# A decoder layer's last stage: more of the sum on TensorE, epsilon as the root's bias, some blocks on VectorE

## The chip, the cores and the metric

One core of a Trainium2 chip. Times are device microseconds of one execution. A measurement is the median of several executions; the profile is of one of them, and its times count from its first instruction. Engines: PE is TensorE, PEld its weight loads, DVE is VectorE, ACT is ScalarE, POOL is GpSimd, SP is the engine that issues most transfers.

## What is computed

The reference is one decoder layer on 32 sequences of 128 tokens with 128 features: a state-space mixer, cross attention and a mixture of 8 experts of which each token takes two, each followed by a residual and a layer norm without scale.

```python
x = _layernorm(x + _L0_attn_ref(x, ...))
x = _layernorm(x + _L0_xattn_ref(x, ctx_1024, ctx_1024, ...))
x = _layernorm(x + _L0_ffn_ref(x, ...))      # 8 experts, top 2

def _layernorm(x, axis=-1, eps=1e-05):
    m = jnp.mean(x, axis=axis, keepdims=True)
    v = jnp.var(x, axis=axis, keepdims=True)
    return (x - m) / jnp.sqrt(v + eps)
```

The stage that matters here is the last line's addition and layer norm, on 4096 tokens.

## The kernel before

The kernel is written by hand, engine by engine: each engine has its own program in order, and semaphores join them. After the mixer and attention, tokens are sent to expert slots, and 71 tiles of 128 slots go through the experts. For each, PE does the products of `gate_up` (L1036) and `down` (L1044), and DVE's `scale_out` (L1665) makes an output row that already holds its weight and half of the residual. POOL then writes the rows with an indirect DMA to the DRAM tensor `parts` (L674), two rows for each token.

The last stage adds these two rows for each token and normalises. It works on 8 groups of 512 tokens (`NG = NB // 4`); partition s holds 4 tokens of a group, the blocks b = 0 to 3, each of 128 features. Every group has buffers of its own (`NQ = NG`), so no group waits for another's buffer. Its parts:

- SP waits until all writes of `parts` have landed, then issues 16 loads, two of 256 KB for each group, into `y_in` (L532, semaphore `f_ld`). After them it waits for each group's `f_n` and stores the group, 256 KB (L538).
- PE adds blocks 0 and 1. It multiplies the identity with the first and then the second part and accumulates both in `bank[g]` (L1053), two products of 256 columns a group. In the trace a product of 32-bit data is two records, so a group has four. The last one raises `f_pe`.
- DVE adds blocks 2 and 3 in SBUF into `fin` (`add_parts`, L1672). `moments` takes the statistics of the four blocks (L1679), `moments_end` the mean and variance of each (L1686) and adds epsilon (L1689, `f_ve`). `shift` takes the reciprocal of the root (L1695) and makes the shift, minus the mean times that (L1697).
- ACT takes the root (`rstd`, L1307) and normalises the four blocks with a scale and a bias for each partition (`normalise_out`, L1314), the last of which raises `f_n`.

The order on DVE is written out: `add_parts(0)`, and then for each g `moments(g)`, `add_parts(g + 1)`, `moments_end(g)`, `shift(g - 1)`. On ACT it is `rstd(g)`, `normalise_out(g - 1)`. So a group's root waits behind the normalisation of the group two before it, and its normalisation behind the root of the next.

Two instructions of DVE that depend on each other are joined by a semaphore (`f_mom` from statistics to aggregates and to the epsilon add, `f_rc` from reciprocal to shift). The function `summed(g, b)` says where a block's sum lies, in PSUM or in `fin`. `eps_pool` is a constant tile that holds epsilon; an earlier stage uses it too.

Of the kernel before, what the change touches and what calls it, by code (L numbers as in the profile page):

```python
# [27 lines left out]
ALU = mybir.AluOpType  # L28
ACT = mybir.ActivationFunctionType
AX_X = mybir.AxisListType.X  # L30
P = 128
EPS = 1e-5
# [13 lines left out]
def build(nc, t, out):  # L46

    NB, S, D = t["x"].shape
    DI = t["L0_attn_W_out"].shape[0]
    NH = t["L0_attn_D"].shape[0]  # L50
    TAPS, _, CC = t["L0_attn_conv_w"].shape
    NS = (CC - DI) // 2
    NPAIR = NB // 2
# [8 lines left out]
    with ExitStack() as ctx:  # L62
        own = [ctx]

        def sb(name, shape, dt=F32):
            return own[-1].enter_context(nc.sbuf_tensor(name, shape, dt))

        def sem(name):
            return ctx.enter_context(nc.semaphore(name))
# [4 lines left out]
        bank = [ctx.enter_context(nc.psum_tensor(f"bank{i}", [P, 512], F32)) for i in range(8)]  # L74


        ident = sb("ident", [P, P])
        x_nat = sb("x_nat", [P, NB, D])
        minus_half = sb("minus_half", [P, 2])
        eps_pool = sb("eps_pool", [P, 2])  # L80
# [11 lines left out]
        TOPK = 2  # L92
# [154 lines left out]
        NG = NB // 4  # L247
        NQ = NG
        y_in = [sb(f"y_in{q}", [P, TOPK, 4, D]) for q in range(NQ)]
        fin = [sb(f"fin{q}", [P, 2, D]) for q in range(NQ)]  # L250
        f_st = [sb(f"f_st{q}", [P, 4, 6]) for q in range(NQ)]
        f_mv = [sb(f"f_mv{q}", [P, 4, 2]) for q in range(NQ)]
        f_ve = [sb(f"f_ve{q}", [P, 4]) for q in range(NQ)]
        f_r = [sb(f"f_r{q}", [P, 4]) for q in range(NQ)]
        f_s = [sb(f"f_s{q}", [P, 4]) for q in range(NQ)]
        f_b = [sb(f"f_b{q}", [P, 4]) for q in range(NQ)]
        f_o = [sb(f"f_o{q}", [P, 4, D]) for q in range(NQ)]
# [47 lines left out]
        m_sg, m_hid, m_o, m_y, m_half = (sem(n) for n in ("m_sg", "m_hid", "m_o", "m_y", "m_half"))  # L305
        p_sc = [sem(f"parts_scattered{q}") for q in range(DEPTH)]
        assert NQ == NB // 4
        f_mom, f_pe, f_rc = sem("f_moments"), sem("f_summed_by_pe"), sem("f_inverted")
        f_c, f_v, f_rr, f_bb, f_n, f_w = sem("f_summed"), sem("f_v"), sem("f_rr"), sem("f_bb"), sem("f_n"), sem("f_written")

        block = ctx.enter_context(nc.Block())
# [80 lines left out]

        def summed(g, b):

            return bank[g][:, b * D:(b + 1) * D] if b < 2 else fin[g % NQ][:, b - 2, :]

        @block.sync
        def _(sp):
# [101 lines left out]
            def find_places(i, q, turn):  # L500
                if q == 0:
                    for table, most, to in ((tile_col, (NE - 1) * F, cols), (tile_row, PAD_ROW + (NE - 1) * P, rows_at)):
                        _, got = nc.values_load_multi_w_load_instructions(
                            table[0:1, bass.ds(i, DEPTH)], engines=[mybir.EngineType.SP], min_val=0, max_val=most,
                            skip_runtime_bounds_check_because="the table holds columns and rows of tiles in these bounds")
                        for k in range(DEPTH):
                            to[k] = got[k]
                    if isinstance(i, int) and i == 0:
                        for k in range(3):
                            sp.wait_ge(wn_taken[k], NE)  # L510
# [24 lines left out]
                load_y(g)  # L535
            for g in range(NG):
                sp.wait_ge(f_n, g + 1)
                sp.dma_start(out_rows[:, g, :, :], f_o[g % NQ][:, :, :]).then_inc(f_w, 16)  # L538
            sp.wait_ge(f_w, 16 * NG)

# [145 lines left out]
        def _(pe):  # L686
# [8 lines left out]
            for g in range(NB // 4):  # L695
# [4 lines left out]
                for k in range(4):  # L700
                    last = pe.transpose(bank[g % 2][:, k * P:(k + 1) * P], x_nat[:, 4 * g + k, :], ident[:, :])
# [8 lines left out]
            for k, name in enumerate(("wq", "wk", "wv", "wo")):  # L710
                last = pe.transpose(bank[4][:, k * P:(k + 1) * P], wx_nat[name][:, :], ident[:, :])
# [309 lines left out]
            def find_cols(i, q, turn):  # L1021
                if q % 2 == 0:
                    first = i - 1 if not isinstance(i, int) or i else 0
                    number = 2 if not isinstance(i, int) or i else 1
                    _, got = nc.values_load_multi_w_load_instructions(
                        tile_col[0:1, bass.ds(first, number)], engines=[mybir.EngineType.PE], min_val=0, max_val=(NE - 1) * F,
                        skip_runtime_bounds_check_because="the table holds min(expert, NE - 1) * F")
                    for k in range(number):
                        cols[k - number + 2] = got[k]
# [17 lines left out]
            tiles(pe, (turn_tile, 1), (gate_up, 0), (find_cols, 0), (down, -1))  # L1047


            for g in range(NG):  # L1050
                pe.wait_ge(f_ld[g % NQ], 16 + 32)
                for k in range(TOPK):
                    last = pe.matmul(bank[g][:, 0:2 * D], ident[:, :], y_in[g % NQ][:, k, 0:2, :], start=(k == 0), stop=(k == TOPK - 1))  # L1053
                last.then_inc(f_pe, 1)

        @block.scalar
        def _(act):
# [246 lines left out]
            def rstd(g):  # L1304

                act.wait_ge(f_v, g + 1)
                nc.scalar.activation(f_s[g % NQ][:, :], f_ve[g % NQ][:, :], ACT.Sqrt).then_inc(f_rr, 1)  # L1307

            def normalise_out(g):

                q = g % NQ
                act.wait_ge(f_bb, g + 1)
                for b in range(4):
                    last = nc.scalar.activation(f_o[q][:, b, :], summed(g, b), ACT.Identity, bias=f_b[q][:, b:b + 1],  # L1314
                                                scale=f_r[q][:, b:b + 1])
                last.then_inc(f_n, 1)
            for g in range(NG):
                rstd(g)
                if g:
                    normalise_out(g - 1)  # L1320
            normalise_out(NG - 1)

        @block.vector
        def _(dve):
# [344 lines left out]
            def add_parts(g):  # L1669
                q = g % NQ  # L1670
                dve.wait_ge(f_ld[q], 16 + 32)
                nc.vector.tensor_tensor(fin[q][:, :, :], y_in[q][:, 0, 2:4, :], y_in[q][:, 1, 2:4, :], ALU.add).then_inc(f_c, 1)  # L1672

            def moments(g):
                q = g % NQ
                dve.wait_ge(f_c, g + 1)
                dve.wait_ge(f_pe, g + 1)
                for b in range(4):
                    last = nc.vector.bn_stats(f_st[q][:, b, :], summed(g, b))  # L1679
                last.then_inc(f_mom, 1)  # L1680

            def moments_end(g):
                q = g % NQ
                dve.wait_ge(f_mom, 2 * g + 1)
                for b in range(4):
                    last = nc.vector.bn_aggr(f_mv[q][:, b, :], f_st[q][:, b, :])  # L1686
                last.then_inc(f_mom, 1)
                dve.wait_ge(f_mom, 2 * g + 2)
                nc.vector.tensor_scalar(f_ve[q][:, :], f_mv[q][:, :, 1], EPS, None, ALU.add).then_inc(f_v, 1)  # L1689

            def shift(g):

                q = g % NQ
                dve.wait_ge(f_rr, g + 1)
                nc.vector.reciprocal(f_r[q][:, :], f_s[q][:, :]).then_inc(f_rc, 1)  # L1695
                dve.wait_ge(f_rc, g + 1)
                nc.vector.scalar_tensor_tensor(out=f_b[q][:, :], in0=f_mv[q][:, :, 0], scalar=-1.0, in1=f_r[q][:, :],  # L1697
                                               op0=ALU.mult, op1=ALU.mult).then_inc(f_bb, 1)
            add_parts(0)
            for g in range(NG):  # L1700
                moments(g)
                if g + 1 < NG:
                    add_parts(g + 1)
                moments_end(g)
                if g:
                    shift(g - 1)
            shift(NG - 1)


# [23 lines left out]
```

## Time and profile before

| what | us |
|---|---|
| median of three runs | 701.91 |
| the three runs | 693.75, 701.91, 704.66 |
| the profiled execution (one of the three) | 704.66 |
| its span, first to last instruction | 702.9 |
| mean granted clock of PE, share of full speed | 0.944 |
| PE, DVE, ACT, POOL busy | 645.8, 426.4, 339.5, 276.6 |

The span is 1.8 us shorter than the execution's own time. A granted clock of 1.00 is 2.4 GHz, 0.50 is 1.2 GHz; a value between is the mean of a stretch in which it changed. In a timeline, neighbouring instructions of one kind are merged: the first number is the first one's start, the second reaches from there to the last one's end.

### The profile page before, as it was taken

The page shows a single profiled execution, that of the slowest core. Times are in us where ns is not written, and L with a number is a line of the kernel's source. Part 1 is how long each engine was busy: PE and PEld are TensorE (multiplying, and loading weights), DVE is VectorE, ACT ScalarE, POOL GpSimd, SP SyncE. Part 2 cuts the span into 40 slices and gives each one's busy share as a digit, 9 for nine tenths or more (in the row PEclk, how much of TensorE's full clock was granted, in tenths as well). Part 3 has the DMA queues.
Part 4 walks back from the last instruction along what each step waited for, and adds up shares of the span by engine and source line. Part 5 has one row for each costly group of instructions (what it writes and reads, how often), then busy time and mean ns, then how long its engine had stood idle before and what let it go on. Part 6 is the DMA issues. An engine that isn't in the chain of part 4 may idle for free.

```text
span 702.9 us, 21397 instructions
## 1 busy us (share of the span) xinstructions
PE 645.8 (92%) x7018; PEld 575.7 (82%) x7019; DVE 426.4 (61%) x1539; ACT 339.5 (48%) x900; POOL 276.6 (39%) x442
## 2 busy tenths in 40 slices
PE   7999999999597999999899999759999999999953
PEld 4999999999465777777677777659999999999941
DVE  5247777777754777778777786533444444444436
ACT  1355555555243655655565564553333333333417
POOL 8046666666300143322223332422434434444420
PEclk7599999999788999999999999889999999999977
DMA  7999992000686576777766651046767767767545
GB/s 217 195 204 210 199 202 55 0 0 0 145 204 145 139 175 163 189 173 170 172 159 172 170 139 36 29 153 211 233 229 235 245 228 238 240 229 235 183 163 211
DMA packets 136971, 117.66 MB, mean 167 GB/s; under 512 B 44396, under 2 KB 107636, under 8 KB 136932
## 3 DMA queue, kind: packets, MB, share of 16 engines
q1 hardware_dynamic: 130548, 107.83, 60.0%
q0 software_dynamic: 4320, 8.92, 4.3%
q10 hardware_dynamic: 2064, 0.40, 0.3%
q8 instruction: 23, 0.38, 0.2%
q14 instruction: 16, 0.13, 0.1%
HBM read 39.99 MB, written 37.50 MB: 110 GB/s over the span
## 4 chain that ended last, share of the span: by engine, by line
PE 72%; DMA 9%; SPq 6%; DVE 6%; issue 3%; ACT 3%; POOL 0%; ACTq 0%; DVEq 0%; POOLq 0%
PE bank L1036 18%; PE bank L1044 9%; PE bank L774 6%; DMA stack<-nm_T 4%; PE bank L755 3%; PE bank L895 2%; PE bank L856 2%; PE bank L879 2%; PE bank L859 2%; PE bank L882 2%; PE bank L899 2%; SPq L450 2%; PE bank L800 2%; PE bank L811 2%; DMA stack<-scr 2%
## 5 line engine op out<-in xcount | busy, mean ns | idle before, releaser
L1036 PE MATMUL bank<-xeT,w_now 128*128 128x128 f32 x1136 | 141.0, 278 | 0.0
L1036 PEld LDWEIGHTS bank<-xeT,w_now 128*128 128x128 f32 x1136 | 135.1, 195 | 0.0
L1495 DVE TENSOR_REDUCE mx<-bank 128x4 f32<-128x512 f32 x128 | 86.5, 686 | 49.4 <-PE bank L859 48.4
L1658 DVE TENSOR_TENSOR hid<-sg,bank 128x512 f32<-128x512 f32 x71 | 48.8, 688 | 97.2 <-PE bank L1036 95.8
L337 POOL TENSOR_TENSOR spare_pool<-minus_half 1x1 f32<-1x1 f32 x87 | 15.9, 183 | 213.3 <-DVE slot_i L1565 107.8
L1198 ACT ACTIVATE pT<-bank 128x512 f32<-128x512 f32 x128 | 72.3, 591 | 46.1 <-PE bank L882 45.9
L674 POOL DMA_INDIRECT parts<-y_out,part_i x71 | 69.8, 983 | 31.4 <-issue 30.2
L1044 PE MATMUL bank<-w_all,hid 128*128 x568 | 75.1, 275 | 0.7 <-DVE y_out L1665 0.7
L655 POOL DMA_INDIRECT slots<-row,slot_i x64 | 62.7, 980 | 19.5 <-issue 19.2
L1044 PEld LDWEIGHTS bank<-w_all,hid 128*128 128x128 f32 x568 | 69.1, 192 | 0.9 <-issue 0.9
L1291 ACT ACTIVATE xeT<-bank 128x128 f32<-128x128 f32 x71 | 19.7, 278 | 95.9 <-PE bank L1017 95.9
L856 PE MATMUL bank<-mask_q,ident_bf 128*128 128x512 bf16 x128 | 51.2, 400 | 9.1 <-DMA stack<-scr 9.0
L1298 ACT ACTIVATE sg<-bank 128x512 f32<-128x512 f32 x71 | 42.4, 597 | 32.0 <-PE bank L1036 32.0
L859 PEld LDWEIGHTS bank<-stack 72*128 72x128 bf16 x512 | 41.4, 101 | 18.4 <-issue 2.8
L879 PE MATMUL bank<-mask_k,ident_bf 128*128 128x512 bf16 x128 | 49.2, 384 | 4.2 <-DMA stack<-nm_T 4.2
L882 PEld LDWEIGHTS bank<-stack 74*128 74x128 bf16 x512 | 39.8, 98 | 15.8 <-issue 0.6
L859 PE MATMUL bank<-stack 72*128 72x128 bf16 x512 | 52.1, 226 | 0.0
L882 PE MATMUL bank<-stack 74*128 74x128 bf16 x512 | 49.9, 219 | 0.0
L605 POOL TENSOR_TENSOR ua<-upto,dt_parts 128x512 fp32r<-128x512 f32 x32 | 34.0, 1063 | 17.2 <-DVE dt_parts L1383 17.2
L774 PE MATMUL bank<-wconv_h,xh 128*128 128x256 f32 x128 | 38.7, 302 | 0.0
L774 PE MATMUL bank<-wconv_h,xl 128*128 128x256 f32 x128 | 36.0, 281 | 0.0
L774 PE MATMUL bank<-wconv_l,xh 128*128 128x256 f32 x128 | 36.0, 281 | 0.0
(258 smaller groups left out, 1499.6 us busy)
## 6 DMA issues: line engine op xcount, KB each, us to landing
w_now<-w_all SPq DMA_DIRECT2D x71, 512.0 KB, 3.3
stack<-scr SPq DMA_DIRECT2D x192, 96.0 KB
slots<-pad_rows SPq DMA_DIRECT2D x8, 2145.0 KB, 27.8
xs_in<-slots SPq DMA_DIRECT2D x71, 65.0 KB, 2.7
y_in<-parts SPq DMA_DIRECT2D x16, 256.0 KB, 5.2
scr<-qk_part SPq DMA_DIRECT2D x16, 192.0 KB
scr<-qk_part SPq DMA_DIRECT2D x32, 96.0 KB
x_nat<-in_x_dram SPq DMA_DIRECT2D x8, 256.0 KB, 7.4
```

Source lines behind the costliest of these rows:

```text
L655: nc.gpsimd.indirect_dma_start(out=slots, out_offset=bass.IndirectOffsetOnAxis(ap=slot_i[p][:, 2 * j + k:2 * j + k + 1], axis=0), in_=row[ ...
L674: nc.gpsimd.indirect_dma_start(out=parts, out_offset=bass.IndirectOffsetOnAxis(ap=part_i[q][:, 0:1], axis=0), in_=y_out[q][:, :], in_offse ...
L774: last = pe.matmul(o, xx[p][:, j, k:k + S], wt[:, k, 0:DI], start=False, stop=(k == TAPS - 1 and wt is wconv_l))
L856: pe.matmul(b[:, :], ident_bf[:, :], mask_q[:, :, :], start=True, stop=False)
L859: last = pe.matmul(b[:, q * P:(q + 1) * P], stack[p][0][0:KROWS, j, h, :], stack[p][1][0:KROWS, j, h, :], start=False, stop=(q == HG - 1))
L879: pe.matmul(b[:, :], ident_bf[:, :], mask_k[:, :, :], start=True, stop=False)
L882: last = pe.matmul(b[:, q * P:(q + 1) * P], stack[p][1][:, j, h, :], stack[p][0][:, j, h, :], start=False, stop=(q == HG - 1))
L1036: last = pe.matmul(b[:, c * P:(c + 1) * P], w_now[q][:, k, c * P:(c + 1) * P], xeT[q][:, :], start=True, stop=True)
L1044: last = pe.matmul(bank[4][:, 0:D], hid[q % 2][:, c * P:(c + 1) * P], mine[:, 0, c * P:(c + 1) * P], start=(c == 0), stop=(c == FC - 1))
L1198: nc.scalar.activation(pT[j][:, g, :], bank[4 + g % 2][:, :], ACT.Exp, scale=HD ** -0.5).then_inc(p_r, 1)
L1495: nc.vector.tensor_reduce(mx[j][:, HG * g:HG * g + HG], bank[2 + g % 2][:, :].rearrange("p (h k) -> p h k", h=HG), AX_X, ALU.max).then_inc ...
L1658: nc.vector.tensor_tensor(hid[q % 2][:, :], sg[q % 2][:, :], bank[2][:, :], ALU.mult).then_inc(m_hid, 1)
```

## The change

Ahead of the stage, behind the last `down` products, PE does six products of the identity with itself, each of 512 columns, into `bank[7]`, which nobody reads. PE adds blocks 0 to 2 (384 columns a product); DVE adds block 3 alone, and `fin` is one block. The variance goes to ACT as it is, and epsilon is the root's bias, a pointer to `eps_pool`; DVE's epsilon add, its semaphore steps and `f_ve` go, and the last aggregate raises `f_v`. In `shift` DVE waits on `f_v` as well. In groups 3, 5 and 7 block 3 is normalised by DVE, with a tensor_scalar right behind the shift; ACT then does three blocks there, and SP waits for both engines before the store.

```diff
-        fin = [sb(f"fin{q}", [P, 2, D]) for q in range(NQ)]
+        fin = [sb(f"fin{q}", [P, 1, D]) for q in range(NQ)]
...
+        by_dve = {3: (3,), 5: (3,), 7: (3,)}
...
-            return bank[g][:, b * D:(b + 1) * D] if b < 2 else fin[g % NQ][:, b - 2, :]
+            return bank[g][:, b * D:(b + 1) * D] if b < 3 else fin[g % NQ][:, 0, :]
...
                 sp.wait_ge(f_n, g + 1)
+                if g in by_dve:
+                    sp.wait_ge(f_nv, sorted(by_dve).index(g) + 1)
...
+            for _ in range(6):
+                pe.matmul(bank[7][:, :], ident[:, :], ident[:, None, :].to_broadcast([P, 4, P]), start=True, stop=True)
             for g in range(NG):
                 pe.wait_ge(f_ld[g % NQ], 16 + 32)
                 for k in range(TOPK):
-                    last = pe.matmul(bank[g][:, 0:2 * D], ident[:, :], y_in[g % NQ][:, k, 0:2, :], start=(k == 0), stop=(k == TOPK - 1))
+                    last = pe.matmul(bank[g][:, 0:3 * D], ident[:, :], y_in[g % NQ][:, k, 0:3, :], start=(k == 0), stop=(k == TOPK - 1))
...
-                nc.scalar.activation(f_s[g % NQ][:, :], f_ve[g % NQ][:, :], ACT.Sqrt).then_inc(f_rr, 1)
+                nc.scalar.activation(f_s[g % NQ][:, :], f_mv[g % NQ][:, :, 1], ACT.Sqrt, bias=eps_pool[:, 0:1]).then_inc(f_rr, 1)
...
-                for b in range(4):
+                for b in range(4 - len(by_dve.get(g, ()))):
...
-                nc.vector.tensor_tensor(fin[q][:, :, :], y_in[q][:, 0, 2:4, :], y_in[q][:, 1, 2:4, :], ALU.add).then_inc(f_c, 1)
+                nc.vector.tensor_tensor(fin[q][:, :, :], y_in[q][:, 0, 3:4, :], y_in[q][:, 1, 3:4, :], ALU.add).then_inc(f_c, 1)
...
-                dve.wait_ge(f_mom, 2 * g + 1)
+                dve.wait_ge(f_mom, g + 1)
                 for b in range(4):
                     last = nc.vector.bn_aggr(f_mv[q][:, b, :], f_st[q][:, b, :])
-                last.then_inc(f_mom, 1)
-                dve.wait_ge(f_mom, 2 * g + 2)
-                nc.vector.tensor_scalar(f_ve[q][:, :], f_mv[q][:, :, 1], EPS, None, ALU.add).then_inc(f_v, 1)
+                last.then_inc(f_v, 1)
...
                 dve.wait_ge(f_rr, g + 1)
+                dve.wait_ge(f_v, g + 1)
                 nc.vector.reciprocal(f_r[q][:, :], f_s[q][:, :]).then_inc(f_rc, 1)
...
+                if g in by_dve:
+                    dve.wait_ge(f_bb, g + 1)
+                    for b in by_dve[g]:
+                        last = nc.vector.tensor_scalar(f_o[q][:, b, :], summed(g, b), f_r[q][:, b:b + 1], f_b[q][:, b:b + 1],
+                                                       ALU.mult, ALU.add)
+                    last.then_inc(f_nv, 1)
```

## Rows read from the trace of the kernel before

**Rows 1.** The page: PE's granted clock in 40 slices, in tenths.

```profile
PEclk7599999999788999999999999889999999999977
```

**Rows 2.** Chain of waits, 655 us to the end: start, us, what.

```profile
668.87 1.79 PE bank L1036 x16
...
674.28 2.27 DMA parts<-y_out,part_i
...
682.14 2.09 PE bank L1053 x4
...
684.32 0.88 DVE f_st L1679 x4
```

**Rows 3.** Timeline, one DVE period: start, us, instruction, out<-in, count.

```profile
690.00 0.50 DVE L1679 BATCH_NORM_STATS2 f_st<-bank 128x6 f32<-128x128 f32 x2
...
690.80 0.41 DVE L1672 TENSOR_TENSOR fin<-y_in 128x256 f32<-128x256 f32 x1
...
691.12 0.37 DVE L1686 BATCH_NORM_AGGREGATE f_mv<-f_st 128x2 f32<-128x6 f32 x4
691.53 0.17 DVE L1689 TENSOR_SCALAR f_ve<-f_mv 128x4 f32<-128x4 f32 x1
691.61 0.17 DVE L1695 RECIPROCAL f_r<-f_s 128x4 f32<-128x4 f32 x1
...
691.81 0.16 DVE L1697 SCALAR_TENSOR_TENSOR f_b<-f_mv,f_r 128x4 f32<-128x4 f32 x1
691.89 0.49 DVE L1679 BATCH_NORM_STATS2 f_st<-bank 128x6 f32<-128x128 f32 x2
```

**Rows 4.** Timeline, ACT's first normalisation and its last groups.

```profile
686.33 0.81 ACT L1314 ACTIVATE f_o<-bank,f_b,f_r 128x128 f32<-128x128 f32 x2
...
695.79 0.81 ACT L1314 ACTIVATE f_o<-bank,f_b,f_r 128x128 f32<-128x128 f32 x2
...
697.48 0.81 ACT L1314 ACTIVATE f_o<-bank,f_b,f_r 128x128 f32<-128x128 f32 x2
...
699.63 0.88 ACT L1314 ACTIVATE f_o<-fin,f_b,f_r 128x128 f32<-128x128 f32 x2
```

**Rows 5.** Timeline, PE, with the idle time before and what ended it.

```profile
672.25 1.15 PE L1044 MATMUL bank<-w_all,hid 128*128 x8 [0.70 <-DVE y_out L1665]
...
679.93 7.62 PE L1053 MATMUL bank<-y_in,ident 128*128 128x256 f32 x20 [6.53 <-DMA y_in<-parts]
...
690.98 1.13 PE L1053 MATMUL bank<-y_in,ident 128*128 128x256 f32 x4 [0.19 <-DMA y_in<-parts]
```

**Rows 6.** By stage: busy PE, PEld, DVE, ACT, POOL, then clock, DMA, GB/s.

```profile
10.00:20.00 10.00, 10.00 (x43) 8.03 (x43) 7.16 (x10) 1.65 (x3) 7.39 (x15) 0.50 0.80 218
...
675.00:676.00 1.00, 0.00 (x0) 0.00 (x0) 0.00 (x0) 0.00 (x0) 0.26 (x1) 0.64 0.20 66
...
684.30:685.50 1.20, 1.20 (x4) 0.93 (x4) 1.18 (x6) 0.00 (x0) 0.00 (x0) 0.50 1.04 384
...
688.00:692.00 4.00, 3.28 (x12) 2.03 (x12) 3.83 (x26) 3.70 (x11) 0.00 (x0) 1.00 0.73 274
...
695.00:696.50 1.50, 0.00 (x0) 0.00 (x0) 1.43 (x11) 1.39 (x6) 0.00 (x0) 0.75 0.21 78
```

**Rows 7.** Groups by form: busy us, mean ns of one, idle before.

```profile
L1516 DVE TENSOR_TENSOR xr<-x_nat,bank 128x128 f32<-128x128 f32 x32 | 9.2, 286 | 2.5 <-PE bank L910 2.2
...
L1438 DVE TENSOR_SCALAR x_nat<-xr,mv,r_ln 128x128 f32<-128x128 f32 x20 | 6.0, 342 | 1.7 <-POOL r_ln L631 1.6
...
L1291 ACT ACTIVATE xeT<-bank 128x128 f32<-128x128 f32 x71 | 19.7, 278 | 95.9 <-PE bank L1017 95.9
...
L1314 ACT ACTIVATE f_o<-bank,f_b,f_r 128x128 f32<-128x128 f32 x16 | 6.4, 453 | 0.5
```

**Rows 8.** An earlier stage: PE's timeline, then the table by stage.

```profile
183.10 0.68 PE L811 MATMUL bank<-w_out,y_sb 128*128 128x128 f32 x4 [1.63 <-DVE ss_eps L1418]
...
183.00:184.00 1.00, 0.90 (x6) 0.80 (x6) 0.59 (x5) 0.98 (x4) 0.66 (x3) 0.88 0.67 201
```

More of the change, by code:

```diff
@@ L249, in build @@
         y_in = [sb(f"y_in{q}", [P, TOPK, 4, D]) for q in range(NQ)]
-        fin = [sb(f"fin{q}", [P, 2, D]) for q in range(NQ)]
+        fin = [sb(f"fin{q}", [P, 1, D]) for q in range(NQ)]
         f_st = [sb(f"f_st{q}", [P, 4, 6]) for q in range(NQ)]
         f_mv = [sb(f"f_mv{q}", [P, 4, 2]) for q in range(NQ)]
-        f_ve = [sb(f"f_ve{q}", [P, 4]) for q in range(NQ)]
         f_r = [sb(f"f_r{q}", [P, 4]) for q in range(NQ)]
@@ L307, in build @@
         assert NQ == NB // 4
-        f_mom, f_pe, f_rc = sem("f_moments"), sem("f_summed_by_pe"), sem("f_inverted")
+        f_mom, f_pe, f_rc, f_nv = sem("f_moments"), sem("f_summed_by_pe"), sem("f_inverted"), sem("f_normalised_by_dve")
+        by_dve = {3: (3,), 5: (3,), 7: (3,)}
         f_c, f_v, f_rr, f_bb, f_n, f_w = sem("f_summed"), sem("f_v"), sem("f_rr"), sem("f_bb"), sem("f_n"), sem("f_written")
```

## The prediction

> **What bounds the kernel now.** The page comes first: the granted clock is high nearly throughout and falls in the last two slices [rows 1]. The change touches only that end, so I left the totals and read the chain of waits from 655 us on. It goes through TensorE (PE) to the last indirect write of `parts`, issued at 674.28, whose landing SP awaits. Then come the loads of `y_in`, then PE's products for group 1, 682.14 to 684.23, then VectorE (DVE) from 684.32 [rows 2]. So 28 us of 702.9 are in play: no result here can be large.
>
> From 684.32 DVE never waits for data. One of its periods, in the timeline from 690.00 to the next group's start at 691.89, is 1.89 us without a hole [rows 3]. The starts within it are: statistics 0, `fin` add +0.80, aggregates +1.12, epsilon add +1.53, reciprocal +1.61, shift +1.81, next group +1.89. ScalarE (ACT) follows DVE until the end: its first normalisation starts at 686.33, its last ends at 699.63 + 0.88 = 700.51. Only in the last groups does it run at its own pace: from the start of group 5's four blocks at 695.79 to that of group 6's at 697.48 is 1.69 with the root inside [rows 4]. It has only some 0.2 us to spare per group beside DVE's 1.89, so a faster DVE will run into ACT.
>
> PE's clock, in the table by stage: it was 2.4 GHz until the last `down` products ended at 673.40, fell at about 675.3 (0.64 is the mean of 675 to 676), and was 1.2 GHz from group 0's products at 679.93 until 685.5, while PE multiplied nearly all the time. Among the products of groups 5 to 7 it was 2.4 GHz [rows 5, 6]. Group 1's four records took 2.09 us at the low clock [rows 2], a later group's 1.13 at the high one [rows 5].
>
> **The change part by part.**
>
> *Six identity products.* A product of 128 columns is two records of 0.112 us at the high clock (1.79 us for 16) [rows 2]. So six of 512 columns are 6 x 4 x 2 x 0.112 = 5.4 us, from 673.4 to about 678.8. PE has nothing else to do until 679.93, so they cost nothing, with a cover of 1.1 us. Without that cover (at the low clock they take 10.8 us, until 684.2) group 0 would start 4.3 us late; but where they begin the clock is high [rows 6]. Nobody waits for them. Their gain is that PE rests 1.1 us instead of 6.5 before group 0. The two falls of this stage came 1.9 and 3.6 us after PE's work ended (673.40 to 675.3, 692.11 to about 695.75) [rows 5, 6], so group 0 should start at the high clock. I assume that it then holds, as it did between the products of groups 5, 6 and 7 [rows 6].
>
> *Three blocks on PE.* Each of a group's four records grows by 128 columns, 0.112 us: 1.13 + 0.45 = 1.58 us at the high clock, and 2.09 + 0.90 = 2.99 at the low one. At the high clock group 1, loaded at 682.14, is summed at 683.72, and its statistics start 0.09 later as before (684.23 to 684.32 [rows 2]), at 683.81 instead of 684.32. The last loads come 1.32 us apart (1.13 of work and 0.19 of rest [rows 5]), so groups are summed ahead of DVE.
>
> *DVE's period.* The `fin` add halves: from 0.41 [rows 3] to the 0.286 of another 128-column add [rows 7], 0.12 saved. Block 2's statistic reads PSUM instead of SBUF: two from PSUM take 0.50, four of both kinds 0.80 until the next start [rows 3], so at most 0.05 more; I take nothing. The epsilon add goes. It stood at +1.53 because it waited for the end of the aggregates, and the reciprocal followed 0.08 later. The reciprocal's operands are long ready, so it can follow the fourth aggregate directly: four take 0.37 to the last one's end, and one instruction of this size 0.16 (the shift) [rows 3], so they start 0.07 apart and the reciprocal stands at +1.12 + 0.29. That saves 0.20; the bound is 0.08, if it has to wait as the epsilon add did. The added wait on `f_v` is for aggregates of the period before and holds nothing. Period: 1.89 - 0.12 - 0.20 = 1.57.
>
> *Epsilon as bias.* The trace has no root with a bias pointer. A normalisation with two pointers takes 453 ns from PSUM, a copy of the same size without one 278 [rows 7]; so one pointer is about 0.09, and the bounds are 0 and 0.18. I take 0.09: ACT's four-block cycle is 1.69 + 0.09 = 1.78.
>
> *Blocks on DVE.* In groups 3, 5 and 7 ACT is spared one normalisation, 0.38 (eight take 3.03, 697.48 to 700.51 [rows 4]): 1.40 a cycle. DVE gains a tensor_scalar with two pointers on 128 columns, 0.34 in the layer norm, at the least the 0.286 of the plain add [rows 7]. It waits for the shift's end, 0.20 after its start, as the shift does for the reciprocal's. The next group starts 0.08 before the end of the instruction ahead, so the period grows by 0.20 + 0.26 - 0.08 = 0.38, in the periods that hold the shifts of groups 3 and 5. Queued behind it on DVE are the next statistics. SP's added wait holds that group's store and, behind it, later stores; but the DVE block ends before ACT's three, so it is met.
>
> *The sum.* Group 1's statistics start at 683.81. ACT's first normalisation came 2.01 after that (686.33 - 684.32), now 2.01 - 0.32 = 1.69: 685.50. From here ACT is the bound: groups 0, 1, 2, 4 at 1.78 (7.12), 3 and 5 at 1.40 (2.80), which puts group 6 at 695.42. DVE comes to group 7 at 683.81 + 6 x 1.57 + 2 x 0.38 = 693.99, and there offers group 6's shift after 0.80 + 0.29 + 0.20 + 0.16 + 0.04 (statistics, aggregates, reciprocal, shift, hand-over): 695.48. So group 6 starts there: the two engines arrive almost together. Seven blocks take 3.03 - 0.38 = 2.65: ACT ends at 698.2 instead of 700.51, and the last store follows as before. Gain 2.3 us. If the reciprocal saves only 0.08, DVE is 7 x 0.12 = 0.8 later and the gain is 1.5. If the root's bias is free, DVE bounds and the gain stays 2.3; at 0.18 ACT is 6 x 0.09 = 0.5 later, gain 1.8.
>
> Stores will start about 0.8 us sooner, while loads still run. A store is 256 KB, half a group's load, so among them it can delay group 7's sum by some 0.7 us: 690.98 + 0.7 + 1.58 = 693.3, still ahead of DVE's 693.99. That cover is 0.7 us.
>
> The profiled execution is the slowest of three, 704.66 (702.9 span and 1.8 around it): 702.4 after. On the median, 701.91 - 2.3 = 699.6.
>
> **The rivals.**
>
> *The clock falls after group 0.* PE then does rest 1.1, work 1.6, rest 0.6 until group 1's data. For it: in an earlier stage the clock fell at about 183.8, in the middle of PE's work, after a rest of 1.63 us that itself followed work [rows 8]. Against it: no rest here is as long. Price: group 1 takes 2.99, its statistics start at 685.22 and not 683.81, all later work shifts by 1.41; gain 0.9, 701.0. PE then works without pause, as it did when the clock came back after 685.5 [rows 6], so later groups are summed in time. [...]
>
> *The products do not hold the clock at all* (the change doesn't do what it says). Group 0 is summed at 682.9 and group 1, since three blocks need 12 x 0.224 = 2.69 a group at the low clock, at 685.6. Gain 0.4 to 0.5, 701.5. The fall at 675.3, 1.9 us after work, speaks for it only if the products don't count as work.
>
> *Slower: PE at the low clock for the whole stage.* Then 2.69 a group is more than ACT's 1.78 and PE becomes the bound: group 7 summed at 679.93 + 2.99 + 7 x 2.69 = 701.75. After that come statistics and group 6's shift (1.5) and seven normalisations (2.65): ACT ends at 706.0, 5.5 later, 707.4. For it: from 10 to 20 us PE was busy all the time at 0.50 [rows 6]. Against: in this very stage the clock came back after 5.6 us of products. It decides from the point where the clock is still low at group 4.
>
> **How the numbers follow.** The clock holds: 0.45. It falls after group 0: 0.35. No effect on it: 0.08. Low throughout: 0.05. Something outside the stage or unseen: 0.07. Forecast 699.6. The three runs of before lie 10.9 us apart, far more than any case moves, and the change touches nothing of where that comes from. So the range goes from the fastest run less the full gain, 693.75 - 2.3 = 691.5, to the slowest less the small one, 704.66 - 0.9 = 703.8. Within this lie the first three cases with their bounds; the slow one is left out. Two per cent, about what a measurement of this kernel tells from no change, is 14 us: half the stage. Faster by that 0.03, same 0.95, slower 0.02, both ends from runs that differ elsewhere.
>
> **What would show it.** Right: clock 1.00 from 673 through group 0, and group 1 summed near 683.7 with about 1.6 for its four records. DVE periods near 1.57 with ACT gapless from the first normalisation to the last, and the stage from the last landing of `parts` to the end 2.3 us shorter. Wrong: a clock of 0.50 within groups 1 to 3, products at 0.45 us or more a record, DVE waiting for PE after group 1, or the reciprocal waiting 0.1 us behind the aggregates. The forecast fails too if ACT's root takes over 0.4, or if stores push a `y_in` load past DVE.

## The result and the profile after

| | before | after |
|---|---|---|
| median of 20 runs each, us | 699.53 | 694.81 |
| lowest, highest | 693.50, 705.89 | 689.59, 704.03 |
| profiled execution, its span | 704.66, 702.9 | 701.98, 700.2 |

The ratio is 0.9938, with an interval of 0.9909 to 0.9967: a little faster, by 4.3 us, and within 2%. It is taken over the runs within 1.5% of the fastest of their kernel, and so is not the ratio of these medians. The forecast was a gain of 2.3 us. A second timing of the same kernel gave 0.9954, 0.9919 to 0.9988.

These totals are coarse for a stage of 28 us. The sharper measure is the stage alone, from the start of the last indirect write to `parts` (674.28 before [rows 2], 673.71 after) to the end of the span. From the unrounded spans, here and below, it is 28.7 us before (28.66 in the expectations) and 26.5 after. ACT's last end lies 26.23 and 24.08 after that write. So the stage gained 2.1 to 2.2 us. All distances "after the last write" below are counted so.

The timeline of the stage after (start, us, engine and line, instruction, out<-in, count, and in brackets the idle time before and what ended it):

```profile
672.67 5.32 PE L1053 MATMUL bank<-ident 128*128 128x512 f32 x12
...
673.71 0.98 POOL L676 DMA_INDIRECT parts<-y_out,part_i  x1 [0.16 <-issue]
...
679.44 1.56 PE L1057 MATMUL bank<-y_in,ident 128*128 128x384 f32 x4 [1.46 <-DMA y_in<-parts]
...
681.65 2.89 PE L1057 MATMUL bank<-y_in,ident 128*128 128x384 f32 x8 [0.65 <-DMA y_in<-parts]
...
683.31 0.69 DVE L1683 BATCH_NORM_STATS2 f_st<-bank 128x6 f32<-128x128 f32 x3 [0.84 <-PE bank L1057]
...
684.85 0.69 DVE L1683 BATCH_NORM_STATS2 f_st<-bank 128x6 f32<-128x128 f32 x3
684.97 1.15 ACT L1318 ACTIVATE f_o<-bank,f_b,f_r 128x128 f32<-128x128 f32 x3
...
685.66 0.28 DVE L1676 TENSOR_TENSOR fin<-y_in 128x128 f32<-128x128 f32 x1
685.85 0.37 DVE L1690 BATCH_NORM_AGGREGATE f_mv<-f_st 128x2 f32<-128x6 f32 x4
...
686.14 0.14 DVE L1698 RECIPROCAL f_r<-f_s 128x4 f32<-128x4 f32 x1
686.32 0.16 DVE L1700 SCALAR_TENSOR_TENSOR f_b<-f_mv,f_r 128x4 f32<-128x4 f32 x1
686.39 0.69 DVE L1683 BATCH_NORM_STATS2 f_st<-bank 128x6 f32<-128x128 f32 x3
686.40 0.29 ACT L1311 ACTIVATE f_s<-f_mv,eps_pool 128x4 f32<-128x4 f32 x1
...
686.57 5.58 PE L1057 MATMUL bank<-y_in,ident 128*128 128x384 f32 x16 [0.29 <-DMA y_in<-parts]
686.59 1.15 ACT L1318 ACTIVATE f_o<-bank,f_b,f_r 128x128 f32<-128x128 f32 x3
...
688.24 0.69 DVE L1683 BATCH_NORM_STATS2 f_st<-bank 128x6 f32<-128x128 f32 x3 [0.22 <-PE bank L1057]
...
689.90 0.35 DVE L1705 TENSOR_SCALAR f_o<-fin,f_r,f_b 128x128 f32<-128x128 f32 x1
690.16 0.69 DVE L1683 BATCH_NORM_STATS2 f_st<-bank 128x6 f32<-128x128 f32 x3
...
691.56 0.30 ACT L1311 ACTIVATE f_s<-f_mv,eps_pool 128x4 f32<-128x4 f32 x1 [0.51 <-DVE f_mv L1690]
...
694.95 0.30 ACT L1311 ACTIVATE f_s<-f_mv,eps_pool 128x4 f32<-128x4 f32 x1 [0.36 <-DVE f_mv L1690]
...
695.21 1.15 ACT L1318 ACTIVATE f_o<-bank,f_b,f_r 128x128 f32<-128x128 f32 x3
...
696.64 1.15 ACT L1318 ACTIVATE f_o<-bank,f_b,f_r 128x128 f32<-128x128 f32 x3
```

Read it in five places. The six products fill PE from 672.67 to 677.99, and it rests 1.46 before group 0. A group's four records take 1.56, for three blocks (before, two blocks took 2.09 at the low clock [rows 2]). DVE's period from 684.85 to 686.39 is 1.54, against 1.89 [rows 3]: the add at +0.81, aggregates +1.00, reciprocal +1.29, shift +1.47. With a moved block it is 1.92 (688.24 to 690.16). At group 4 DVE waits 0.22 for PE, which waited for that group's load (686.57). And ACT's two brackets of idle time at the end, 0.51 ahead of group 5's root and 0.36 ahead of group 7's, name DVE: ACT is not the bound there. Its cycle without waiting is 1.62 (684.97 to 686.59), and it keeps that pace without idle time until DVE's wait at group 4.

The clock in the table by stage (busy PE, PEld, DVE, ACT, POOL, then granted clock, DMA, GB/s), where before it was 0.50 [rows 6]:

```profile
678.00:680.00 2.00, 0.56 (x2) 0.43 (x3) 0.29 (x1) 0.00 (x0) 0.00 (x0) 1.00 1.02 328
...
681.00:682.00 1.00, 0.35 (x1) 0.30 (x2) 0.89 (x5) 0.00 (x0) 0.00 (x0) 1.00 1.09 381
...
694.00:696.00 2.00, 0.00 (x0) 0.00 (x0) 1.75 (x12) 1.64 (x6) 0.00 (x0) 0.78 0.64 236
```

It is 1.00 through both rests and falls only near 695, after the last sums.

### The profile page after: what moved, and what is told of

Same layout as the page of the kernel before. It is cut to its first block, busy times and chain, and to the rows that moved or that the text cites. A ratio compares the mean times of both kernels' runs of the same rounds, so it can differ in the third digit from the quotient of the medians.

```text
span 700.2 us, 21424 instructions
## 1 busy us (share of the span) xinstructions
PE 652.1 (93%) x7030; PEld 576.7 (82%) x7031; DVE 425.1 (61%) x1534; ACT 338.4 (48%) x897; POOL 276.6 (40%) x442
## 4 chain that ended last, share of the span: by engine, by line
PE 72%; DMA 10%; SPq 6%; DVE 6%; issue 3%; ACT 2%; POOL 0%; ACTq 0%; DVEq 0%; POOLq 0%
PE bank L1038 18%; PE bank L1046 9%; PE bank L776 7%; PE bank L757 3%; DMA stack<-scr 3%; DMA stack<-nm_T 3%; PE bank L858 2%; PE bank L861 2%; SPq L450 2%; PE bank L881 2%; PE bank L897 2%; PE bank L884 2%; SPq L440 2%; PE bank L802 2%; PE bank L813 2%
```

## The experiments

All but the last two are one profiled execution each. As the part before the stage differs from run to run by several us, they are compared by the stage.

**What the products are worth.** Without them:

```diff
-            for _ in range(6):
-                pe.matmul(bank[7][:, :], ident[:, :], ident[:, None, :].to_broadcast([P, 4, P]), start=True, stop=True)
```

> The changed kernel without the six products ahead of the stage. Measured by the stage, from the start of the last indirect write to the end of the span: 28.66 us before, 26.49 with the change. Theory (the products keep the clock high): the clock is low for groups 0 and 1, group 1's statistics start some 11.3 us after that write instead of 9.60, stage 28.2 (27.8 to 28.4). Rival (the loads set the pace and PE's clock costs nothing): stage 26.4 to 26.8.

Measured: stage 28.0 us, group 1's statistics 11.44 after the last write instead of 9.60. DVE's timeline, then the table by stage of this kernel:

```profile
674.95 0.69 DVE L1681 BATCH_NORM_STATS2 f_st<-bank 128x6 f32<-128x128 f32 x3 [2.76 <-PE bank L1055]
...
677.46 0.69 DVE L1681 BATCH_NORM_STATS2 f_st<-bank 128x6 f32<-128x128 f32 x3 [1.14 <-PE bank L1055]
```

```profile
671.00:674.00 3.00, 2.08 (x3) 1.17 (x4) 0.29 (x1) 0.00 (x0) 0.00 (x0) 0.50 0.98 305
674.00:677.00 3.00, 3.00 (x6) 1.51 (x5) 1.37 (x9) 0.30 (x1) 0.00 (x0) 0.50 1.01 380
677.00:679.00 2.00, 2.00 (x7) 1.14 (x6) 1.50 (x11) 0.13 (x1) 0.00 (x0) 0.96 1.05 395
```

DVE waits 2.76 and 1.14 us for PE at the low clock. So 1.5 of the change's 2.1 us hang on the products, and the loads don't hide PE. The rest of the change keeps 0.6.

**The products alone**, on the kernel before (the same two lines added).

> The kernel before with the six products added and nothing else. Theory: group 1 is summed 0.96 us sooner at the high clock (1.13 instead of 2.09), DVE's periods stay at 1.89, stage 27.7 instead of 28.66. Rival (the loads of later groups take the gain back, as one did with the change): stage 28.4 to 28.7. Second rival (the clock falls after group 0): group 1's products take 2.09 again, 28.6.

Measured: 29.3 us, 0.7 longer than before. PE's timeline and the table by stage:

```profile
678.18 1.13 PE L1055 MATMUL bank<-y_in,ident 128*128 128x256 f32 x4 [1.54 <-DMA y_in<-parts]
680.90 9.19 PE L1055 MATMUL bank<-y_in,ident 128*128 128x256 f32 x28 [1.59 <-DMA y_in<-parts]
```

```profile
679.00:680.00 1.00, 0.31 (x2) 0.00 (x0) 0.59 (x3) 0.00 (x0) 0.00 (x0) 0.90 0.96 363
...
681.00:686.00 5.00, 5.00 (x12) 3.97 (x13) 3.62 (x23) 1.32 (x5) 0.00 (x0) 0.50 1.04 383
```

Group 0 runs at the high clock (1.13), but the clock falls near 679.8, in the rest behind it, and group 1 runs at the low one: the second rival of this run. Nothing of the products' gain is left at group 1: its statistics start 2.18 after its load, as they did before. The stage is even longer, and outside all three ranges, because that load landed 8.54 after the last write, 0.7 later than before.

**A product in that rest**, to test that the rest let the clock fall:

```diff
                 last.then_inc(f_pe, 1)
+                if g == 0:
+                    pe.matmul(bank[7][:, :], ident[:, :], ident[:, None, :].to_broadcast([P, 4, P]), start=True, stop=True)
```

> The kernel before with the six products and one more right behind group 0's sums; without that one the clock fell 2 us after them, and group 1's statistics started 2.18 us after its load instead of 1.22. Theory (the rest behind group 0 let the clock fall): the clock stays at 1.00 until after group 7, group 1's load to statistics 1.2 to 1.3, the distance from there to ACT's last end 16.2 as in the kernel before. Rival (the clock falls by chance, whatever PE does there): it is 0.50 within groups 1 to 4 again, 2.1 to 2.2.

Measured: clock 1.00 until after group 7, group 1's load to statistics 1.24, from there to ACT's last end 16.28, stage 28.1. PE's timeline and the table by stage:

```profile
675.25 1.02 PE L1058 MATMUL bank<-ident 128*128 128x512 f32 x2
676.63 1.13 PE L1055 MATMUL bank<-y_in,ident 128*128 128x256 f32 x4 [0.36 <-DMA y_in<-parts]
```

```profile
677.00:682.00 5.00, 3.02 (x12) 1.69 (x10) 4.47 (x32) 2.32 (x8) 0.00 (x0) 1.00 1.03 381
```

That is what the theory expects. It is one execution of each.

**Two blocks on PE**, with everything else of the change (`fin`, `summed`, PE's product and the add back to before).

> The changed kernel with PE adding two blocks and DVE two again. To be free of the load's chance, two distances: from group 1's load to its statistics 1.66 us with the change, and from its statistics to ACT's last end 14.48. Theory (DVE bounds): 1.22 for the first, as PE's records are shorter, and 14.48 + 6 x 0.13 = 15.26 for the second; both together 0.3 more, so the third block on PE is worth only that. Rival (ACT bounds): the second stays 14.5, and the third block is a loss of 0.44.

Measured: load to statistics 2.18 and not 1.22, from there to ACT's last end 15.00, stage 28.0. DVE's period is 1.67, as the theory has it. The second distance came 0.26 below the theory's 15.26: the 14.48 holds 0.30 that DVE lost at group 4 with the change (1.84 from group 3's statistics to group 4's), and here it lost nothing. The first distance missed, because here too the clock fell behind group 0:

```profile
672.00:673.00 1.00, 0.38 (x2) 0.00 (x0) 0.51 (x3) 0.00 (x0) 0.00 (x0) 1.00 0.94 291
673.00:676.00 3.00, 2.19 (x5) 1.84 (x6) 1.10 (x8) 0.30 (x1) 0.00 (x0) 0.54 0.97 356
```

So both kernels with the six products, two blocks on PE and nothing between the groups lost the clock there, after work of 1.13 us and a rest of 1.43 and 1.59. The kernels with three blocks kept it, after work of 1.56: in five profiles with rests of 0.65 to 1.26, and in two (below) with hardly any. Ahead of group 0, behind 5.3 us of products, rests of up to 1.61 (two queues, below) did not make it fall, so the length of the rest does not decide by itself. Whether behind group 0 the longer work or the shorter rest decides, these runs don't separate.

**ACT or DVE as the bound.** First all blocks back on ACT:

```diff
-        by_dve = {3: (3,), 5: (3,), 7: (3,)}
+        by_dve = {}
```

> The changed kernel with all blocks normalised by ACT. The prediction took ACT as the bound, 1.78 a cycle; in the profile after it takes 1.60 and waits for DVE. Theory now (DVE bounds, 1.54 plus 0.38 with a moved block): DVE gets 2 x 0.38 sooner to the last group, ACT has one block more at the end, so the three moved blocks are worth nothing, stage 26.3 to 26.7. Rival (the prediction's: ACT bounds): three blocks more on ACT, 3 x 0.38, stage 27.4 to 27.7.

Measured: stage 27.1, outside both ranges, since group 1's load landed at 8.60 and not at 7.94. Free of that, from group 1's statistics to ACT's last end it is 14.45, with the change 14.48. So the three moved blocks are worth nothing. ACT's timeline there (roots, each with the first of the blocks behind it), with DVE's last aggregates:

```profile
686.80 0.29 ACT L1311 ACTIVATE f_s<-f_mv,eps_pool 128x4 f32<-128x4 f32 x1
...
686.99 1.15 ACT L1318 ACTIVATE f_o<-bank,f_b,f_r 128x128 f32<-128x128 f32 x3
...
688.40 0.30 ACT L1311 ACTIVATE f_s<-f_mv,eps_pool 128x4 f32<-128x4 f32 x1
688.59 1.17 ACT L1318 ACTIVATE f_o<-bank,f_b,f_r 128x128 f32<-128x128 f32 x3
...
689.26 0.38 DVE L1690 BATCH_NORM_AGGREGATE f_mv<-f_st 128x2 f32<-128x6 f32 x4
...
690.00 0.32 ACT L1311 ACTIVATE f_s<-f_mv,eps_pool 128x4 f32<-128x4 f32 x1
```

Four blocks and a root take 1.60 (686.99 to 688.59), without idle time, with the epsilon pointer in them. At this pace, against DVE's 1.54, ACT is a little behind in this run: group 7's root (690.00) starts 0.36 after the aggregates that it needs have ended (689.64). So with every block on ACT it is ACT that sets the end, by about 0.3, and with the moved blocks it is DVE. The two are nearly equal, and the end is the same.

Then the epsilon add back on DVE (`f_ve`, its wait and the root's input as before; the wait on `f_v` in `shift` goes):

> The changed kernel with the epsilon add back on DVE and the root without a bias pointer. Theory (DVE bounds): periods of 1.74 instead of 1.54; less the 0.2 that DVE waited for PE at group 4, the last group's statistics start 0.9 later, stage 27.4. Rival (ACT bounds): DVE's 0.2 is hidden, the root is 0.09 shorter, stage 26.3 to 26.6.

Measured: stage 28.0; group 1's load 0.2 later than with the change; from its statistics to ACT's last end 15.73 instead of 14.48.

```profile
676.65 0.70 DVE L1684 BATCH_NORM_STATS2 f_st<-bank 128x6 f32<-128x128 f32 x3
...
678.33 0.16 DVE L1702 SCALAR_TENSOR_TENSOR f_b<-f_mv,f_r 128x4 f32<-128x4 f32 x1
678.41 0.69 DVE L1684 BATCH_NORM_STATS2 f_st<-bank 128x6 f32<-128x128 f32 x3
...
678.53 1.15 ACT L1319 ACTIVATE f_o<-bank,f_b,f_r 128x128 f32<-128x128 f32 x3
```

DVE's period is 1.76 to 1.77 (676.65 to 678.41), some 0.03 more than the theory had, and the normalisation of each group up to the sixth starts 0.04 after the shift that it needs, as at 678.53. So the add is worth 1.25 us of stage, more than the 0.9 expected: DVE bounds, and ACT follows it.

**Block 3 of group 6 on DVE too** (`6: (3,)` added to `by_dve`):

> The changed kernel with block 3 of group 6 on DVE too, so that ACT has six blocks behind the last group's root and not seven. Theory: one block less at the end, 0.37; from group 1's statistics to ACT's last end 14.1 instead of 14.48. Rival (the extra instruction delays the shift of group 7 that ACT then waits for): 14.4 to 14.6.

Measured: 14.05, stage 26.4. A block moved from the tail is worth 0.4, as the theory has it. If group 7's block is worth as much, then those of groups 3 and 5 cost about 0.4 together, since all three came to nothing; no run moves the tail's blocks alone.

**Loads from two queues.** ACT waits for the four scatter semaphores and issues the second parts:

```diff
             for g in range(NG):
-                load_y(g)
+                sp.dma_start(y_in[g % NQ][:, 0, :, :], by_token[:, 0, g, :, :]).then_inc(f_ld[g % NQ], 16)
...
             nc.scalar.preload_act_table_set("sqrt_and_others")
+            for q in range(DEPTH):
+                act.wait_ge(p_sc[q], 16 * len(range(q, NTILE, DEPTH)))
+            for g in range(NG):
+                act.dma_start(y_in[g % NQ][:, 1, :, :], by_token[:, 1, g, :, :]).then_inc(f_ld[g % NQ], 16)
```

> The changed kernel with the loads of the second parts issued by ACT, behind the same four waits as SP's, so that two queues issue 8 loads each instead of one queue 16 at 0.47 us each. Theory (the first groups' loads are late because they are issued one behind the other): group 1's load lands 0.5 to 0.9 sooner, 7.0 to 7.4 us after the last indirect write and not 7.9 to 8.6, stage 25.6 to 26.0 instead of 26.49. Rival (the DMA engines are full in any case): landings and stage as with the change, 26.4 to 27.2.

Measured: group 1's load at 7.22 after the last write (670.97) at the latest, stage 25.7. In its timeline the issues end after 4 us instead of 8, and PE goes from group 0 to group 1 without a rest:

```profile
673.38 3.86 SPq L530 DMA_DIRECT2D y_in<-parts  x8
673.39 3.98 ACTq L1306 DMA_DIRECT2D y_in<-parts  x8
...
676.85 2.89 PE L1052 MATMUL bank<-y_in,ident 128*128 128x384 f32 x8 [1.61 <-DMA y_in<-parts]
```

**The change timed again, and both improvements together** (group 6 and two queues).

> The changed kernel once more, timed anew. The stage is 2.1 us shorter in the profile, the first timing gave a ratio of 0.9938, 4.3 us. Theory (the change gains in its stage alone): 0.997, 2.1 us, with an interval that reaches 0.994; stage 26.4 to 27.1 as the load of group 1 falls. Rival (something outside the stage gains too): 0.994 again, with an interval that leaves 0.997 out.

> The changed kernel with both things that helped: the second parts' loads issued by ACT, and block 3 of group 6 on DVE. Theory (they lie at the two ends of the stage and add): 25.63 - 0.4 = 25.2 from the last indirect write to the end, 3.4 less than before; ratio 0.995. Rival (with the first groups sooner DVE meets the loads of later groups): 25.6, ratio 0.9955. The two times can't be told apart, the stages can.

Measured: the change again 0.9954 (0.9919 to 0.9988), stage 26.6, the last write at 676.78 of its profile. Its interval holds 0.997, the theory's value, and does not rule out 0.994. The combination 1.000 (0.9959 to 1.0041), stage 25.7, the rival's figure: from group 1's statistics (8.90) DVE comes to group 2 before that group's load (9.31) is summed, and waits 0.5. So the stage of the combination is 0.8 us shorter than the change's and 3.0 shorter than before's, no shorter than with two queues alone, but its time shows no gain over the kernel before, and it is not shown to beat either.

What lies outside the stage stays open. The stage explains a ratio of 0.997. The first timing's interval just leaves that out, the second's holds it; 0.9957, the combination's stage gain, lies just outside the low end of its interval. Up to the last write all these kernels do the same work, apart from the first of the products and where buffers lie, and yet it falls anywhere between 665.1 and 676.8 us in their profiles. Much of this spread arises in the first 50 us, by PE's clock. From 20 to 30 us PE is busy all the time in both of these profiles, the first of before, the second of the combination:

```profile
20.00:30.00 10.00, 10.00 (x49) 9.41 (x47) 0.07 (x1) 2.99 (x7) 0.00 (x0) 0.50 1.21 206
```

```profile
20.00:30.00 10.00, 10.00 (x88) 9.54 (x88) 3.83 (x16) 4.76 (x11) 0.00 (x0) 1.00 1.21 189
```

At 0.50 it gets through 49 records and at 1.00 through 88, and the same instruction of DVE (the one that writes `b_sb`) starts at 51.78 and at 44.86. Six of the twelve profiles are low there and six high, kernels built on before and kernels built on the change on either side; what decides between them is not shown. Differences of 1 to 2 us between totals can't be laid to the change.

## Why the prediction was right, and where not

**The products.** Right in cost and in effect: 5.32 us (5.4 forecast), no one waits for them, group 0 starts at the high clock, and without them the stage is 28.0 (a gain of 0.4 to 0.5 was forecast for that case, 0.6 measured).

**The clock behind group 0.** The forecast took the hold, with the fall as a rival at 0.35. It held with the change, also when profiled again. But the rival is real: it happened in both kernels with two blocks. The Trainium skill's page "TensorE: Matmul & The Clock Gate", section "Loop structure matters more than you think", warns that with a long wait for a transfer ahead of every product PE goes cold. The runs with two blocks show such a fall ahead of group 1, in rests of only 1.43 and 1.59, and there was none with the change, whose products wait for their loads too. That the third block makes PE's work longer there was counted as a cost alone; it may also help to keep the clock.

**Group 1's statistics.** 0.51 sooner was forecast, 0.44 came, 10.04 to 9.60 after the last write; the load landed 0.08 later.

**DVE's period.** 1.57 and 1.95 forecast, 1.54 and 1.92 measured. The reciprocal did follow the aggregates directly, at +1.29 against +1.61 [rows 3], and the epsilon add proved worth 1.25 us.

**ACT as the bound: the step that failed.** "ACT's four-block cycle is 1.69 + 0.09 = 1.78" and "From here ACT is the bound" were wrong: the cycle is 1.60 to 1.62. The 0.09 was right, as the root did go from 0.20 to 0.30. The 1.69 was not ACT's own pace. In the trace of before, the start at 697.48 that ends this distance [rows 4] has two instructions ahead of it:

```profile
697.26 0.20 ACT L1307 ACTIVATE f_s<-f_ve 128x4 f32<-128x4 f32 x1
697.28 0.16 DVE L1697 SCALAR_TENSOR_TENSOR f_b<-f_mv,f_r 128x4 f32<-128x4 f32 x1
```

The shift ends at 697.44, and the normalisation starts 0.04 later, the same hand-over as behind every shift that ACT waits for. ACT's root ended only at 697.46. Where ACT waits for nothing, the normalisation starts 0.10 before the root's end (after: 686.59, against 686.40 + 0.29 = 686.69), which would have been 697.36. So some 0.12 of the 1.69 was a wait for DVE, and ACT's own cycle before was about 1.57. With 0.09 for the bias, and 0.04 less for the block that moved from SBUF to PSUM (two from PSUM take 0.81, two from SBUF 0.88 [rows 4]), this gives the measured 1.62. The 1.57 is worked out, as no run has the old root without this wait. Beside a DVE of 1.54, ACT then falls behind by only 0.07 a group, and the blocks of groups 3 and 5, taken from it, cost DVE what they save ACT: in the change DVE bounds from group 4 on, and the sign that the forecast named, ACT gapless to its last block, did not come (it waits 0.51 and 0.36). That the forecast came out near is in part luck: it had both engines arrive together at group 6, so that either bound gives about the same end, and it had said that DVE bounds, with the same gain, if the bias is free.

**"Groups are summed ahead of DVE"** failed once: group 4's load came 12.86 after the last write and held DVE by 0.22. The last loads' spacing had been taken for all. The period there was 1.84, 0.30 too long.

**The sum.** 2.3 forecast (its own terms, 695.48 + 2.65 = 698.13, give 2.4), 2.1 to 2.2 in the stage. Too small were 0.07 at group 1, 0.30 at group 4 and 0.10 from group 7's statistics to the start of group 6's blocks (1.59 for 1.49). The other way went 0.17 in DVE's shorter periods and 0.07 in the last seven blocks (2.58 for 2.65). The measured medians moved by more, with wide intervals. The time of 699.6 lies 4.8 above the measured median: 2.4 of it because the three runs of before that it started from were slower than the 20, the rest because the medians moved by 4.7 and not by 2.3.

**The rival on the other side**, PE at the low clock for the whole stage, did not occur in any run.

## What to carry to other kernels

Before a distance between two starts is taken for an engine's own pace, look at what released each of them: a start that stands just behind another engine's end holds a wait, even where the engine shows no idle time. Before moving work from one engine to another, find in the trace whose idle time names whom; moved from the engine that waits to the one that is waited for, it gains nothing except at the very end. Where two engines are nearly equal, as here at 1.54 and 1.60, one moved block can change which of them is waited for. Where a stage begins with a wait for transfers, work that nobody reads can be worth more than everything else in the change, but look whether the clock outlives the next rest.

## What the runs showed of the hardware

- PE's granted clock fell in rests of 1.43 and 1.59 us behind 1.13 us of work, and stayed through rests of up to 1.61 behind 5.3 us, of up to 1.26 behind 1.56, and in the run with a product between, of 1.17 behind 1.13 (ahead of group 4).
- From 20 to 30 us PE was busy all the time in the profiles of before and of the combination, at 0.50 in the one and at 1.00 in the other, with 49 and 88 records done.
- The same load of 0.5 MB, issued the same way behind the same wait, landed between 7.86 and 8.60 us after the last indirect write, in nine profiles. This alone moves the start of group 1 by up to 0.7 us, more than a moved block is worth (0.4).
- Issued from two queues, the 16 loads took 4.0 us of issue instead of 7.9, and the second group had landed 0.7 us sooner.
